# Second edge sort of a graph network: row scatters to memory replaced by one-hot and staircase products on TensorE

**Profile.** One profiled execution on the slowest core, in us unless ns is written; L12 is line 12 of the kernel. 1 busy time (PEld: TensorE's weight loads), 2 busy tenths in 40 slices (PEclk: granted clock), 3 DMA queues, 4 the chain that ended last, 5 costly groups with the idle time before them and its releaser, 6 DMA issues.

```text
span 2991.4 us, 37782 instructions
## 1 busy us (share of the span) xinstructions
PE 1951.2 (65%) x10220; PEld 1725.8 (58%) x10220; DVE 1632.7 (55%) x5158; ACT 892.4 (30%) x2543; POOL 2152.5 (72%) x2168
## 2 busy tenths in 40 slices
PE   2687778884333333322997157787787688888885
PEld 1365555563333333322996157777777488888885
DVE  9988877774222222247775044554554755445545
ACT  0054445553000000001112133444443444434441
POOL 4877777777777777778777777777775277777771
PEclk9999999998555555555556667777776667666765
DMA  2000000001322222230000144444445244444442
GB/s 85 1 3 5 5 5 5 5 5 26 111 80 77 77 80 77 76 37 1 2 2 16 31 117 131 128 128 131 128 128 102 91 129 127 128 131 128 128 120 31
DMA packets 127567, 210.78 MB, mean 70 GB/s; under 512 B 59466, under 2 KB 70412, under 8 KB 126988
## 3 DMA queue, kind: packets, MB, share of 16 engines
q0 software_dynamic: 82944, 146.87, 18.6%
q1 hardware_dynamic: 44428, 61.51, 7.3%
HBM read 193.75 MB, written 14.47 MB: 70 GB/s over the span
## 4 chain that ended last, share of the span: by engine, by line
POOL 55%; issue 20%; DVE 12%; DMA 7%; PE 5%; ACT 1%; POOLq 0%; DVEq 0%; ACTq 0%
POOL arena L1161 13%; POOL kv L804 13%; POOL grouped_d L601 11%; POOL sorted_d L592 10%; POOL kv L1161 9%; DMA arena<-kv_d,S 4%; DVE arena L386 3%; DMA kv<-kv_d,S 3%; PE PS L536 1%; DVE work L1181 1%; DVE work L1198 1%; DVE red L1186 1%; DVE arena L384 1%; PE PS L510 1%; PE PS L1378 1%
## 5 line engine op out<-in xcount | busy, mean ns | idle before, releaser
L1161 POOL DMA_INDIRECT arena<-kv_d,S x528 | 513.7, 973 | 160.8 <-issue 152.9
L601 POOL DMA_INDIRECT grouped_d<-pay,rows x416 | 446.7, 1074 | 170.1 <-issue 131.9
L1263 PE MATMUL PS<-work,R 128*128 128x128 f32 x1760 | 530.6, 399 | 28.5 <-DVE work L1198 28.0
L804 POOL DMA_INDIRECT kv<-kv_d,S x440 | 426.6, 969 | 134.1 <-issue 132.0
L1253 PE MATMUL PS<-arena,work 128*128 x1760 | 378.6, 382 | 204.7 <-DVE work L1181 188.9
L592 POOL DMA_INDIRECT sorted_d<-S,rows x416 | 413.8, 995 | 134.9 <-issue 134.2
L1161 POOL DMA_INDIRECT kv<-kv_d,S x352 | 344.8, 979 | 175.9 <-issue 101.1
L1253 PEld LDWEIGHTS PS<-arena,work 128*128 128x128 f32 x1760 | 327.8, 278 | 216.5 <-issue 215.6
L885 PE MATMUL PS<-R,work 128*128 x880 | 215.5, 427 | 341.8 <-DVE work L846 341.7
L1263 PEld LDWEIGHTS PS<-work,R 128*128 128x128 f32 x1760 | 382.0, 268 | 42.1 <-issue 41.9
L885 PEld LDWEIGHTS PS<-R,work 128*128 128x128 f32 x880 | 195.7, 328 | 361.8 <-issue 361.8
(11 more groups left out here) (253 smaller groups left out, 3052.2 us busy)
## 6 DMA issues: line engine op xcount, KB each, us to landing
work<-segT_d SPq DMA_DIRECT2D x165, 256.0 KB, 3.5
kv<-kv_d,S POOLq DMA_INDIRECT x792, 2.5
arena<-kv_d,S POOLq DMA_INDIRECT x528, 2.8
grouped_d<-pay,rows POOLq DMA_INDIRECT x416
sorted_d<-S,rows POOLq DMA_INDIRECT x416
kv_d<-arena SPq DMA_DIRECT2D x12, 512.0 KB, 2.9
sorted_d<-S SPq DMA_DIRECT2D x1, 2200.0 KB, 7.7
S<-sorted_d SPq DMA_DIRECT2D x1, 2200.0 KB, 8.2
```

Of the source, the lines that this page charges most:

```text
L601: gp.indirect_dma_start(out=grouped_d, out_offset=bass.IndirectOffsetOnAxis(ap=rows1[0:n, t:t + 1], axis=0), in_=pay1[0:n, t, :], in_offse ...
L804: gp.indirect_dma_start(out=kv[:, g % SLOTS, j, 0:2 * D0], out_offset=None, in_=kv0_d, in_offset=bass.IndirectOffsetOnAxis(ap=S0[:, t, 1:2 ...
L1161: gp.indirect_dma_start(out=ring[s][:, j, :], out_offset=None, in_=kv1_d[l], in_offset=bass.IndirectOffsetOnAxis(ap=S1[:, t, 1:2], axis=0) ...
L1263: nc.tensor.matmul(PS[:, ds(blocks[g % 3][j] * DM, DM)], R[:, s, j, :], vw[:, n % 3, j, :], start=False, stop=True, skip_group_check=True)
```

**Timings so far.**

- median of 3 runs: 2992.78 us (2992.72 to 2992.86)
- the profiled execution's own time: 2993.2 us
- its span in the trace: 2991.4 us
- busy, share of the span: GpSimd (POOL): 2152.5 us, 72%
- TensorE (PE): 1951.2 us, 65%
- VectorE (DVE): 1632.7 us, 55%
- ScalarE (ACT): 892.4 us, 30%
- mean granted TensorE clock: 0.706 of full speed

**Task.**

```python
def _layernorm(x, eps=1e-05):
    return (x - x.mean(-1)) / sqrt(x.var(-1) + eps)

def layer0(h, src, dst, bias, Wq, bq, Wk, bk, Wv, bv, Wo, bo):      # 3125 nodes, 53125 edges, 8 heads of 8
    q, k, v = ((h @ W + b).reshape(3125, 8, 8) for W, b in ((Wq, bq), (Wk, bk), (Wv, bv)))
    logits = sum(q[dst] * k[src], -1) * 8 ** -0.5 + bias
    attn = segment_softmax(logits, dst)                              # groups are the edges with one dst
    return segment_sum(v[src] * attn, dst).reshape(3125, 64) @ Wo + bo

def layer1(e, rows, cols, qT, kT, vT, scale, bias):                  # 4 heads of 32, run twice
    q, k, v = e[rows] @ qT, e[cols] @ kT, e[cols] @ vT
    att = exp(clip(einsum('ehd,ehd->eh', q, k), -10, 10))
    att = att / (segment_sum(att, rows)[rows] + 1e-08)
    return layer_norm(segment_sum(att * v, rows) + e) * scale + bias

h = maximum(_layernorm(x), 0)
x = x + layer0(h, src, dst, edge_attr_8, ...)
h = maximum(_layernorm(x), 0)
e = h @ W_P_w + W_P_b + W_pos
e = layer1(layer1(e, src, dst, ...), src, dst, ...)                  # grouped by src this time
x = x + e @ inv_w + inv_b
```

**Patch.** The second sort no longer goes through DRAM. Each edge is packed into one number, (dst*128 + src mod 128) + 1, split into two words of at most 11 bits that are exact in f16. For a column of 128 edges VectorE makes two 128x128 matrices that hold a word at the edge's lane (one-hot times word), ScalarE makes a 128x440 matrix whose entries are the sign of (tile number - edge's tile + 0.5), and TensorE sums their products over all 416 columns in two PSUM banks: 832 matmuls 128x128 by 128x440 in f16. Differences of neighbouring columns of the sums then give the two words of every place in `S1` (`turned_vector`). The running counts of all four quarters (three steps with each group of four gathered tiles) and these products (from about group 17 of 110 on) are placed within layer 0's gather. The count's set-up (`group_vector`) moves from the kernel's start to behind the first sort. All 416 scatters of the second sort, its fill and its reload go.

```diff
-EARLY, BESIDE, BETWEEN = 104, 0, 8
 PC = EC // 4
+STEPS = 3
+CG = EC // EG
+INV = 2
+FREE = 68
...
+def turned_groups(g):
+    per, first = 4 * (2 * NB + 1) // STEPS // 4, 4 * NG // 4
+    at = lambda n: min(CG, max(0, (n - per) * CG // (first - per - 3)))
+    return range(at(g), at(g + 1))
...
+        lanes = take(2 * INV, EG, P, dt=f16)
...
+        stairs = take(INV, EG, T, dt=f16)
...
-                    if 0 <= c - QUAD * EG < 3 * (2 * NB + 1):
-                        n = c - QUAD * EG
-                        group_step(dve, 1 + n // (2 * NB + 1), n % (2 * NB + 1))
...
         def scatters_gpsimd(gp):
-            gp.wait_ge(s_fill, 32)
-            scatter1_gpsimd(gp, range(EARLY))
+            gp.wait_ge(s_fill, 16)
             gp.wait_ge(s_pay, 1)
             gp.wait_ge(s_paya, 1)
-            at = EARLY
             for q in range(NQ):
                 scatter0_gpsimd(gp, q)
-                scatter1_gpsimd(gp, range(at, at + BESIDE))
-                at += BESIDE
-            scatter1_gpsimd(gp, range(at, at + BETWEEN))
 
         def group_vector(dve):
-            vstep(nc.vector.tensor_scalar(blk_i, src1, 7, None, ALU.logical_shift_right))
-            vstep(nc.vector.tensor_copy(blk_f, blk_i))
-            nc.vector.tensor_scalar(pay1[:, :, 0:1], src1.unsqueeze(2), P - 1, None, ALU.bitwise_and)
-            nc.vector.tensor_copy(pay1[:, :, 1:2], dst1.unsqueeze(2))
+            vstep(nc.vector.tensor_scalar(word_i, src1, 7, None, ALU.logical_shift_right))
+            vstep(nc.vector.tensor_copy(blk_f, word_i))
+            vstep(nc.vector.tensor_scalar(word_i, src1, P - 1, None, ALU.bitwise_and))
+            vstep(nc.vector.scalar_tensor_tensor(place_f, dst1, float(P), word_i, ALU.mult, ALU.add))
+            vstep(nc.vector.tensor_scalar(back1[:, :], src1, float(NPAD), None, ALU.is_lt))
+            vstep(nc.vector.scalar_tensor_tensor(place1, place_f, 1.0, back1[:, :], ALU.add, ALU.mult))
+            vstep(nc.vector.tensor_scalar(word_i, place1, LOW - 1, None, ALU.bitwise_and))
+            vstep(nc.vector.tensor_copy(low1[:, :], word_i))
+            vstep(nc.vector.tensor_scalar(word_i, place1, LOW.bit_length() - 1, None, ALU.logical_shift_right))
+            vstep(nc.vector.tensor_copy(high1[:, :], word_i))
...
-            for n in range(2 * NB + 1):
-                group_step(dve, 0, n)
...
                 vstep(nc.vector.tensor_copy(place1[:, cols], place_f[:, cols]))
-                vstep(nc.vector.tensor_scalar(hi1[:, cols], place1[:, cols], 7, None, ALU.logical_shift_right))
-                vstep(nc.vector.tensor_scalar(lo1[:, cols], place1[:, cols], P - 1, None, ALU.bitwise_and))
-                nc.vector.scalar_tensor_tensor(rows1[:, cols], lo1[:, cols], float(T), hi1[:, cols], ALU.mult,
-                                               ALU.add).then_inc(s_row1, 1)
+                vstep(nc.vector.tensor_scalar(digit1, place1[:, cols], 7, None, ALU.logical_shift_right))
+                nc.vector.tensor_scalar(back1[:, cols], digit1, -1.0, 0.5, ALU.mult, ALU.add)
+                vstep(nc.vector.tensor_scalar(word_i[:, cols], place1[:, cols], P - 1, None, ALU.bitwise_and))
+                nc.vector.tensor_copy(lane1[:, cols], word_i[:, cols]).then_inc(s_row1, 1)
+                dve.wait_ge(s_row1, k + 1)
+
+        def lanes_vector(dve, m):
+            s = 2 * (m % INV)
+            since(dve, s_turn1, m - INV + 1)
+            for j in range(EG):
+                c = m * EG + j
+                for n, word in enumerate((low1, high1)):
+                    done = nc.vector.tensor_scalar(lanes[:, s + n, j, :], iota16[:, :], lane1[:, c:c + 1],
+                                                   word[:, c:c + 1], ALU.is_equal, ALU.mult)
+            done.then_inc(s_lane1, 1)
+
+        def stairs_scalar(act, m):
+            act.wait_ge(s_row1, m * EG // PC + 1)
+            since(act, s_turn1, m - INV + 1)
+            for j in range(EG):
+                c = m * EG + j
+                done = nc.scalar.activation(stairs[:, m % INV, j, :], iota_t, ACT.Sign, bias=back1[:, c:c + 1])
+            done.then_inc(s_stair, 1)
+
+        STAIRS = [banks[2 + n][:, 0:T] for n in range(2)]
+
+        def turn_tensor(pe, m):
+            s = 2 * (m % INV)
+            pe.wait_ge(s_lane1, m + 1)
+            pe.wait_ge(s_stair, m + 1)
+            for j in range(EG):
+                c = m * EG + j
+                for n in range(2):
+                    done = nc.tensor.matmul(STAIRS[n], lanes[:, s + n, j, :], stairs[:, m % INV, j, :], start=c == 0,
+                                            stop=c == EC - 1)
+            done.then_inc(s_turn1, 1)
+
+        def turned_vector(dve):
+            dve.wait_ge(s_turn1, CG)
+            sums = [bwd_flat[:, n * T:(n + 1) * T] for n in range(2)]
+            words = [bwd_flat[:, (2 + n) * T:(3 + n) * T] for n in range(2)]
+            word = bwd_flat[:, 4 * T:5 * T]
+            word_n = bwd_flat[:, 5 * T:6 * T].bitcast(i32)
+            none = bwd_flat[:, 6 * T:7 * T]
+            for n in range(2):
+                done = nc.vector.tensor_copy(sums[n], STAIRS[n])
+            vstep(done)
+            for n in range(2):
+                nc.vector.tensor_tensor(words[n][:, 0:1], sums[n][:, 0:1], sums[n][:, T - 1:T], ALU.add)
+                done = nc.vector.tensor_tensor(words[n][:, 1:T], sums[n][:, 1:T], sums[n][:, 0:T - 1], ALU.subtract)
+            vstep(done)
+            vstep(nc.vector.scalar_tensor_tensor(word, words[1], float(LOW), words[0], ALU.mult, ALU.add))
+            vstep(nc.vector.tensor_scalar(none, word, 0.0, float(FAR), ALU.is_equal, ALU.mult))
+            vstep(nc.vector.tensor_scalar(word, word, 0.5, -1.0, ALU.mult, ALU.add))
+            vstep(nc.vector.tensor_scalar(word_n, word, 0.0, None, ALU.max))
+            vstep(nc.vector.tensor_scalar(S1[:, :, 0:1], word_n.unsqueeze(2), P - 1, None, ALU.bitwise_and))
+            vstep(nc.vector.tensor_tensor(S1[:, :, 0:1], S1[:, :, 0:1], none.unsqueeze(2), ALU.add))
+            nc.vector.tensor_scalar(S1[:, :, 1:2], word_n.unsqueeze(2), 7, None,
+                                    ALU.logical_shift_right).then_inc(s_S1, 1)
+            dve.wait_ge(s_S1, 1)
...
+                for n in range(g * STEPS, min((g + 1) * STEPS, 4 * (2 * NB + 1))):
+                    group_step(dve, n // (2 * NB + 1), n % (2 * NB + 1))
+                for m in turned_groups(g):
+                    lanes_vector(dve, m)
...
                 done.then_inc(s_qe0, 1)
+                for m in turned_groups(g - 1):
+                    turn_tensor(pe, m)
+            for m in turned_groups(NG - 1):
+                turn_tensor(pe, m)
...
-                nc.scalar.copy(values[:, g * TG:(g + 1) * TG, :], kv[:, g % SLOTS, :, D0:2 * D0]).then_inc(s_vc, 1)
+                nc.scalar.copy(values[:, g * TG:(g + 1) * TG, :], kv_near[:, g % SLOTS, :, D0:2 * D0]).then_inc(s_vc, 1)
+                for m in turned_groups(g):
+                    stairs_scalar(act, m)
...
+            turned_vector(dve)
...
-            sp.wait_ge(s_sc1, 16 * EC)
-            sp.dma_start(S1[:, :, :], grouped_d.rearrange("(p t) w -> p t w", p=P)).then_inc(s_S1, 16)
...
-            scatter1_gpsimd(gp, range(EARLY + NQ * BESIDE + BETWEEN, EC))
...
-            dve.wait_ge(s_ends, 64)
-            group_vector(dve)
             keys_vector(dve)
             sort_vector(dve)
             dve.wait_ge(s_x, 32)
             norm_vector(dve, 0, hs_early, sq_early)
+            group_vector(dve)
...
-            group_tensor(pe)
             sort_tensor(pe)
             turned_tensor(pe, 0, hs_early)
             project0_tensor(pe)
             pe.wait_ge(s_pjs, NB)
+            group_tensor(pe)
```

More of the change, by code:

```diff
@@ L33 @@
 CLAMPED = "the vector engine clamps the block numbers to the last block"
-EARLY, BESIDE, BETWEEN = 104, 0, 8
 PC = EC // 4
+STEPS = 3
+CG = EC // EG
+INV = 2
+FREE = 68
+LOW = 2048
 C = -(-NB // CB)
@@ L40 @@
 assert T * P + P > E + NB * (P - 1) and T % BC == 0 and BC % TG == 0
-assert EC % 4 == 0 and EARLY <= PC and EARLY + NQ * BESIDE + BETWEEN < EC
+assert EC % 4 == 0 and PC % EG == 0 and T * (LOW - 1) < 1 << 24 and NPAD * P < LOW * LOW and T <= 512
+def turned_groups(g):
+    per, first = 4 * (2 * NB + 1) // STEPS // 4, 4 * NG // 4
+    at = lambda n: min(CG, max(0, (n - per) * CG // (first - per - 3)))
+    return range(at(g), at(g + 1))
+assert turned_groups(NG - 1).stop == CG
+assert all(m // (PC // EG) < (g + 1) * STEPS // (2 * NB + 1) for g in range(NG) for m in turned_groups(g))
 def build(nc, x, src, dst, edge_attr, wq, bq, wk, bk, wv, bv, wo, bo, wp, wpb, wpos, qT, kT, vT,
@@ L66, in build @@
         sorted_d = dram("sorted_d", [P * T, W0P])
-        grouped_d = dram("grouped_d", [P * T, 2], i32)
         segT0_d = dram("segT0_d", [T, P], bf16)
@@ L90, in build @@
         span0 = sb("span0", [1, HI], i32)
-        pay1 = sb("pay1", [P, EC, 2], i32)
-        rows1 = sb("rows1", [P, EC], i32)
```

(47 more changed lines are left out.)

**Forecast.** GpSimd's issuing was taken to bound the kernel where the change acts. 2993 less 76 (start) less 70 (middle) plus 20 (price in layer 0's gather) gave 2867 us, 8 times in 10 between 2820 and 2925.

**After the run.** Change in run time: -4.9%.

The changed kernel takes 2846.06 us (median of 8 runs, 2843.47 to 2849.56) against 2991.32 us of the kernel before (8 runs, 2990.62 to 2992.86): ratio 0.9513, 95% interval 0.9503 to 0.9524. It is 145.3 us faster; 2867 us had been forecast.

A forecast was written before the change was run, and what follows sets the result against it.

The forecast's parts named there:

- The end of layer 0: Between layer 0 and the later layers: the 78.6 us wait for regrouped edges goes, about 8 us of unpacking come: 70 us gained.
- The start: Up to layer 0's gather: 416 scatters end near 672 us, VectorE near 595; gather starts near 681, not 757: 76 us gained.
- the first places: First sort: its first places come about 34 us earlier, near 131 us, as VectorE's second-sort work ahead of and within it goes.
- the 70 us of counting: VectorE's work within the first sort on the second sort's other three quarters: 32 us scans, 15 three reductions, the rest products.
- The price in the gather: Layer 0's gather: 20 us allowed for groups in which it waits; TensorE 550 of 568 us busy at clock 0.50.
- VectorE's share: Layer 0's gather: about 95 us of counting and perhaps 170 us of one-hots bring VectorE to some 425 of 568 us.
- the way to a slower kernel: Layer 0's gather bound by VectorE, TensorE, VectorE order, 6.8 us or more a group, not 5.2: costs 175 us, 3020 us; slower: 0.05.

**Why the prediction was right, point by point.**

**The main cause.** Each scatter of the second sort held GpSimd's queue for 1.3 to 1.5 us, and where the change acts that queue set the pace. Without the 416 scatters, and with the counting out of the first sort, layer 0's gather starts 77.1 us earlier (757.6 to 680.5 us). The later layers' gather follows layer 0's by 352.1 us instead of 421.2. With 304 unread scatters put back between the two gathers the kernel took 66.3 us more; with 104 put back at the front, 49.5 us more. Nobody waited for the data of these, so the two runs price the issue slots alone. The landing and the reload had a part of some 4 us: the next gather started 5.4 us behind the start of the last real scatter, 1.3 us behind that of the last unread one. Most of the slots' time wasn't to be gained: the 304 scatters between the gathers took 415 us, but the other engines' work on layer 0 fills some 350 us of that stretch by itself.

**The end of layer 0, forecast at 70 us, measured 69.1.** The wait of 78.6 us for the regrouped edges went; the unpacking cost 6.1 us where 8 were put in, and the first gather of the later layers starts 3 us behind the end of the projections.

**The start, forecast at 76 us, measured 77.1, by a sum with two faults that did no harm.** The forecast let the first places come 34 us earlier; they came at 125.5 us instead of 165.2, 39.7 us. It also took the 70 us of counting off VectorE's time in full and had VectorE finish near 595 us. It finished at 637. The batches of places took 532.9 us from first to last before and 511.5 after, only 21.4 us less. One part of the gap is in the 70 us itself: it adds up rows of single instructions, whose records overlap their neighbours', and VectorE's busy time from the first batch to the last fell by only 47.7 us (432.2 to 384.5). The other part is idle time, 127.5 us instead of 100.8, because VectorE then waited longer for TensorE's products in the sort. In the kernel before, from 165 to 698 us:

```profile
DVE arena L443 <- PE PS L536: 65.9, 120, 0.7
DVE arena L437 <- PE PS L533: 16.1, 61, 0.3
```

and in the kernel after, from 125 to 637 us:

```profile
DVE arena L472 <- PE PS L562: 78.4, 144, 0.7
DVE arena L466 <- PE PS L559: 26.4, 100, 0.3
```

These waits grew by 22.8 us. Here busy time that was taken from an engine in a loop with another came back in part as waiting. The error didn't reach the time, since GpSimd's 416 scatters, issued without a gap until 669.4 us, ended later still. But the two limits are close, and this is why neither part alone gives the 77.1 us: with the scatters taken away and the counting left in the sort, the gather started 18.7 us earlier; with the counting moved and 104 unread scatters put in at the front, 29.8 us earlier, 18.9 of them because unread scatters wait for no places of VectorE.

**The price in the gather, forecast at 20 us, measured 3.8. This is the term that was mis-sized**, and it makes 16.2 us of the gap of 21 us to the forecast. Of the rest, 1.5 us are a kernel before that measured less this time, 1.1 us lie in the later layers, 0.2 in the start and the end of layer 0 together, and 1.8 us are the difference between medians and profiled executions. The 20 us stood for a TensorE at 550 of 568 us: 217 as before and 832 products at 0.4 us each, with the clock staying at 0.50. For that clock the 0.4 was near: in the kernel after, two products in a row start 0.367 us apart (median) where the granted clock is 0.50, and 0.186 us apart where it is 1.00. It was near by luck, as it was the mean length of another row's records, which overlap; that row's busy time, 530.6 us for 1760, is 0.30 each.

The clock didn't stay there. It was 0.50 up to the first products (33 of 83 us busy) and 0.79 to 0.86 with them (59 to 70% busy, by windows of some 100 us). The products came to 222.6 us busy, 0.27 each, and TensorE's other work in the gather to 124 us instead of 217: 346 us, not 550. Even with all 832 products made twice the kernel took 2847.83 us, 1.8 us more, at clocks up to 1.00. No run held the clock at 0.50 with the products, so what that would have cost stays open. The Trainium skill, "TensorE: Matmul & The Clock Gate", Part 1, has the half rate as the idle state which activity releases; the rise from 0.50 to 0.79 and more with the products agrees, while 185 us at 0.50 with TensorE busy throughout, shown in the last section, don't.

**VectorE's share came out as forecast, in part by luck, and VectorE is the next limit.** 425 of 568 us were forecast, 418 of 563 measured. Of the terms, the one-hots took 197 us where 170 had been put, and what is left for the counting is 61 us where 95 had been put. With the one-hots made twice VectorE was busy for up to 98.7 of 100 us, GpSimd waited 108.6 us for it, and the kernel took 2936.69 us, 90.6 more. So the way to a slower kernel that the forecast named, a gather paced by the other engines, exists; the change stops some 145 us of VectorE's time short of it.

**What to carry to other kernels.**

Where one queue of indirect DMAs bounds a kernel, count its issues: each of the 416 taken out held it for 1.3 to 1.5 us, and moving the data by products on engines that idle under that queue's pace was nearly free. But a slot is only worth its time where nothing else holds the stage; here the gain came to 0.35 us a scatter (145.3 us for 416). Ask at each end of the removed work which limit stands next; two that lie close give their gain only together. Before filling a stretch, find the fullest of the engines that must keep its pace (here VectorE, not TensorE), and add up its many small operations. Price a matmul by the distance from one start to the next at the clock that the stretch will have; the mean length of a record counts overlapping time twice.

**What the runs showed of the hardware that was not expected.**

**A busy TensorE doesn't always get the upper clock level.** In the segment sums of the kernel after (f32, 128x72 outputs) TensorE was busy without a gap and the granted clock was 0.50, its lower level (1.2 GHz), for all 185 us; in the gather with f16 products 440 columns wide it had 0.86 at 68 of 100 us busy:

```profile
1050.00:1150.00 100.00, 68.43 (x361) 44.23 (x361) 70.90 (x268) 60.12 (x115) 76.22 (x79) 0.86 0.31 80
...
1337.00:1522.00 185.00, 184.12 (x863) 184.13 (x864) 132.06 (x547) 23.33 (x107) 0.00 (x0) 0.50 0.00 1
```

What sets the two apart (the type, the width, or the weight loads, which ran beside the matmuls for 184 of the 185 us) wasn't tried. The busy share of the profile doesn't tell it.

**GpSimd's issue slowed beside some VectorE instructions, not with VectorE's busy share.** The mean gather took 969 ns with VectorE busy for 160 of 568 us, 978 ns with 418 of 563, and 960 ns with 599 of 658, where the one-hots were made twice. But the mean hides what ran beside it. In the kernel before, 14 scatters ran mainly beside the 128x440 scans of layer 0's softmax and took 1.63 us each, where 94 with no VectorE instruction beside them took 0.96:

```profile
1338.03 1.05 DVE L906 TENSOR_TENSOR_SCAN work<-gate,S 128x440 f32<-128x440 f32 x1
1338.99 1.05 DVE L904 TENSOR_TENSOR_SCAN kv<-gate,S 128x440 f32<-128x440 f32 x1
1339.18 1.62 POOL L601 DMA_INDIRECT grouped_d<-pay,rows  x1 [0.30 <-issue]
```

Gathers had a smaller cost of this kind: 108 that ran mainly beside the 128x512 one-hot of layer 0's gather took 1.04 us on average, against 0.94 with nothing beside them, while 164 of the kernel after that ran beside the new 128x128 one-hots took 0.96. The Trainium skill, "GPSIMD Engine Reference", Key points, warns of contention for the SBUF interfaces that the two engines share, with VectorE instructions in a 2-port mode or with two inputs in SBUF. The scans have two and agree. This is read from what ran side by side; no run took one of these instructions away.

**The pace of scatters isn't one number.** The same scatter of 8-byte rows was issued each 1.36 us beside the softmax of layer 0 and each 1.42 us beside the sort's counting pass, the first sort's each 1.31 us; single ones took up to 6 us. In the counting pass VectorE compares tiles of 128x512 with both inputs in SBUF, and in the kernel before the 51 scatters beside it from 60 to 140 us took 1.27 us each.
